# One-hot, map, taps, a copy and the convolution's tiling rearranged in a fused graph-attention-convolution kernel

### What is the reference?

```python
x = x + silu(batchnorm(hypergraph_conv(groupnorm(x))))  # incidence: distance between tokens < 16
t = tokens(x)
n = layernorm(t)
t = t + softmax(n @ n.T) @ n                            # one head over 256 tokens of 32 channels
u = layernorm(t)
w = straight-through one-hot of softmax(log_weights + gumbel)      # 4 experts
for i, frac in enumerate((1, 2, 4, 8)):                 # only the chosen expert has weight
    ui = u[:, :256 // frac]
    s_i = causal_conv(ui, 16 spectral filters phi, +/- sign) mixed by M_phi_plus, M_phi_minus (32 x 32 each)
    s_i += sum over 3 lags of shifted(ui) @ M_u[i]
t = t + sum_i w_i * s_i
```

### What was edited?

1. POOL makes the one-hot in front of its wait for the exponential, with a signal of its own.
2. VectorE makes vert in front of rw, and TensorE multiplies it in front of the first mix; one more mix product comes behind the product with the batch statistics.
3. The taps of the first pair are cut into four quarters of two steps each. They take the places of the fillers in the first layer norm: in front of the product with silu, in front of the variance, in front of `turn_rows` and in front of the scores. The centring of x comes in front of them all. ScalarE copies the second half of the mix only behind its load of the Exp table; the high part of quarter 1 moves from ScalarE to VectorE, that of quarter 3 from VectorE to ScalarE; x1 moves behind the low part of quarter 1.
4. VectorE, not ScalarE, copies the attention's product to o_sb; the low parts of quarters 2 and 3 come behind wo, t2 behind the copies of v2.
5. PA is 2 instead of 4. A step shifts by 8 tokens and has 64 stationary columns; for each step one matmul writes partitions 0 to 63 (images 0 and 2) and one writes partitions 64 to 127 (images 1 and 3), each with up to 256 moving columns. yb has half the columns, and the back products take 64 columns each.

The diff, cut to its core:

```diff
-PA = P // C
+PA = 2
+NP = P // (C * PA)
...
+            pool.wait_ge(sem("fmax"), 1)
+            pool.tensor_scalar(onehot, ranked, fmax, 1.0, ALU.is_equal, ALU.mult).then_inc(sem("onehot"), 1)
             pool.wait_ge(sem("expl"), 1)
...
-            link(pool.tensor_scalar(onehot, ranked, fmax, 1.0, ALU.is_equal, ALU.mult))
+            pool.wait_ge(sem("onehot"), 1)
...
+            mixed(0)
             act.wait_ge(sem("halves"), 1)
...
             tables(ACT.Exp)
+            mixed(1)
             g_high(0)
-            g_high(1)
...
-            act.wait_ge(sem("av"), B)
-            act.activation(o_sb[:, :], chainA[:, 0:T], ACT.Copy).then_inc(sem("o"), 1)
             tables(ACT.Sqrt)
+            g_high(3)
...
+            pe.wait_ge(sem("weight_in"), 16)
+            pe.wait_ge(sem("vert"), 1)
+            pe.matmul(convps, sml[:, P_WT:P_WT + P], vert[:, :], start=False, stop=True).then_inc(sem("conv_psum"), 1)
             pe.wait_ge(sem("m_in"), 16)
             pe.wait_ge(sem("rw"), 1)
             mix(0, 0)
...
+            mix(0, 1)
             mix(1, 0)
             mix(1, 1)
+            pe.matmul(quad[:, 0, 0:T], cst[:, CENTER:CENTER + P], x_sb[:, :], start=True, stop=False)
...
-            taps((0, 1))
-            pe.matmul(quad[:, 0, 0:T], cst[:, CENTER:CENTER + P], x_sb[:, :], start=True, stop=False)
-            keep_busy(quad[:, 2, :], WARM_SILU)
+            taps((0, 1), 0, 2)
             pe.wait_ge(sem("silu"), 1)
...
-            keep_busy(quad[:, 2, :], WARM_XM)
+            taps((0, 1), 2, 4)
             variance(1)
-            keep_busy(quad[:, 2, :], WARM_STD)
+            taps((0, 1), 4, 6)
             pe.wait_ge(sem("rstd"), 1)
             turn_rows(chainA, rstd, "rstdc_psum")
-            keep_busy(quad[:, 2, :], WARM_Z)
+            taps((0, 1), 6, EG)
...
-                    mm = pe.matmul(acc[:, :, lag:HT], g[:, s, :, :].rearrange("p e a -> p (e a)"),
-                                   v2[:, part, :, begin + lag:begin + HT],
...
+                    for j in range(NP):
+                        acc = gbank[half][64 * j:64 * j + 64, 0:T].rearrange("p (b t) -> p b t", t=HT)
+                        mm = pe.matmul(acc[:, :, lag:HT], g[:, s, :, :].rearrange("p e a -> p (e a)"),
+                                       v2[:, part, j:B:NP, begin + lag:begin + HT],
...
-                    for b in range(B):
-                        mm = pe.matmul(backbank[half][32 * b:32 * b + 32, begin:HT * half + HT],
+                    for b in range(B // NP):
+                        mm = pe.matmul(backbank[half][64 * b:64 * b + 64, begin:HT * half + HT],
...
+            dve.wait_ge(sem("vert_psum"), B)
+            dve.wait_ge(sem("rdegc"), 1)
+            dve.tensor_tensor(vert[:, :], quad[:, 0, 0:T], rdegc[:, :], ALU.mult).then_inc(sem("vert"), 1)
             settle()
...
+            g_high(1)
             g_low(0)
...
+            dve.wait_ge(sem("av"), B)
+            dve.tensor_copy(o_sb[:, :], chainA[:, 0:T]).then_inc(sem("o"), 1)
...
+            g_low(2)
+            g_low(3)
```

More of the change, by code:

```diff
@@ L51 @@
 WARM_EDGES = 448
-WARM_START, WARM_SILU, WARM_STD, WARM_Z, WARM_XM = 9, 2, 2, 1, 1
+WARM_START, WARM_STD, WARM_Z, WARM_XM = 9, 2, 1, 1
 def stu_hybrid_kernel(nc, x, consts, small, mfilt, phi, mu, out):
@@ L135, in stu_hybrid_kernel @@
         v2 = sb("v2", [P, 2, B, T], F16)
-        yb = sb("yb", [P, B, T])
+        yb = sb("yb", [P, B // NP, T])
         res = sb("res", [P, T])
@@ L205, in _ @@
             link(pool.tensor_tensor(lrec, lsum, minus, ALU.pow))
-            pool.wait_ge(sem("fmax"), 1)
             link(pool.tensor_scalar(soft, expl, lrec, 0.0, ALU.mult, ALU.add))
-            link(pool.tensor_scalar(onehot, ranked, fmax, 1.0, ALU.is_equal, ALU.mult))
+            pool.wait_ge(sem("onehot"), 1)
             link(pool.tensor_tensor(wts, onehot, soft, ALU.subtract))
@@ L292, in _, with mixed @@
             act.activation(rdegc[:, :], gbank[1][:, 0:T], ACT.Copy).then_inc(sem("rdegc"), 1)
-            for n in range(2):
+            def mixed(n):
                 act.wait_ge(sem(f"mix_psum{n}"), 2)
@@ L354, in turn_rows, with taps @@
                             mm.then_inc(sem(signal), 1)
-            def taps(pair):
-                for e in range(EG):
+            def taps(pair, first=0, last=EG):
+                for e in range(first, last):
                     for n in pair:
@@ L455, in _ @@
             mix(0, 0)
[L456 to L459, removed]
             pe.wait_ge(sem("bnst"), 1)
@@ L530, in convolve @@
             def convolve(half, g, part, steps, first=False, last=False):
-                acc = gbank[half].rearrange("p (b t) -> p b t", b=B)
                 for s in steps:
@@ L535, in convolve @@
                     lag = max(0, -begin)
-                    mm = pe.matmul(acc[:, :, lag:HT], g[:, s, :, :].rearrange("p e a -> p (e a)"),
-                                   v2[:, part, :, begin + lag:begin + HT],
[L538 to L541, removed]
+                    for j in range(NP):
+                        acc = gbank[half][64 * j:64 * j + 64, 0:T].rearrange("p (b t) -> p b t", t=HT)
+                        mm = pe.matmul(acc[:, :, lag:HT], g[:, s, :, :].rearrange("p e a -> p (e a)"),
+                                       v2[:, part, j:B:NP, begin + lag:begin + HT],
+                                       start=(first and s == steps[0]), stop=(last and s == steps[-1]),
+                                       skip_group_check=True)
+                        if last and s == steps[-1]:
+                            mm.then_inc(sem("stu_psum"), 1)
             def steps(half, zero_last=False):
@@ L701, in _ @@
             dve.tensor_scalar(rw[:, :], cst[:, REP_K:REP_K + P], sc_m, wsp, ALU.mult, ALU.mult).then_inc(sem("rw"), 1)
-            dve.wait_ge(sem("vert_psum"), B)
-            dve.wait_ge(sem("rdegc"), 1)
-            dve.tensor_tensor(vert[:, :], quad[:, 0, 0:T], rdegc[:, :], ALU.mult).then_inc(sem("vert"), 1)
             mark(dve.tensor_scalar(gamma2, sml[:, P_GAMMA:P_GAMMA + 1], 0.5, None, ALU.mult))
@@ L731, in _ @@
                                      op0=ALU.add, op1=ALU.mult).then_inc(sem("silu"), 1)
-            dve.wait_ge(sem("silu"), 1)
-            dve.tensor_tensor(x1[:, :], silu[:, :], x_sb[:, :], ALU.add).then_inc(sem("x1"), 1)
             dve.wait_ge(sem("sq"), 1)
@@ L745, in _ @@
             g_low(1)
+            dve.wait_ge(sem("silu"), 1)
+            dve.tensor_tensor(x1[:, :], silu[:, :], x_sb[:, :], ALU.add).then_inc(sem("x1"), 1)
             dve.wait_ge(sem("exp"), B)
@@ L751, in _ @@
             dve.reciprocal(rden[:, 1, :], den[:, 1, :]).then_inc(sem("rden"), 1)
-            g_low(2)
+            dve.wait_ge(sem("av"), B)
+            dve.tensor_copy(o_sb[:, :], chainA[:, 0:T]).then_inc(sem("o"), 1)
             dve.wait_ge(sem("o"), 1)
@@ L756, in _ @@
             dve.tensor_tensor(wo[:, :], gbank[1][:, 0:T], o_sb[:, :], ALU.mult).then_inc(sem("wo"), 1)
-            dve.wait_ge(sem("wo"), 1)
-            dve.tensor_tensor(t2[:, :], wo[:, :], x1[:, :], ALU.add).then_inc(sem("t2"), 1)
-            g_high(3)
+            g_low(2)
+            g_low(3)
             dve.wait_ge(sem("sq"), 2)
@@ L764, in _ @@
             dve.reciprocal(rstd[:, :], std[:, :]).then_inc(sem("rstd"), 1)
-            g_low(3)
             dve.wait_ge(sem("xm"), 2)
@@ L782, in _ @@
                .then_inc(sem("v_dve"), 1)
+            dve.wait_ge(sem("wo"), 1)
+            dve.tensor_tensor(t2[:, :], wo[:, :], x1[:, :], ALU.add).then_inc(sem("t2"), 1)
             dve.wait_ge(sem("mask"), 1)
@@ L786, in _ @@
                 t = slice(HT * half, HT * half + HT)
-                dve.wait_ge(sem("stu_psum"), half + 1)
-                dve.tensor_tensor(yb[:, :, t], gbank[half].rearrange("p (b t) -> p b t", b=B),
-                                  maskp[:, t].unsqueeze(1).broadcast_to([P, B, HT]), ALU.mult).then_inc(sem("stu"), 1)
+                dve.wait_ge(sem("stu_psum"), NP * (half + 1))
+                dve.tensor_tensor(yb[:, :, t], gbank[half][:, 0:T].rearrange("p (b t) -> p b t", t=HT),
+                                  maskp[:, t].unsqueeze(1).broadcast_to([P, B // NP, HT]), ALU.mult).then_inc(sem("stu"), 1)
             dve.wait_ge(sem("t2"), 1)
@@ L792, in _ @@
                 t = slice(HT * half, HT * half + HT)
-                dve.wait_ge(sem(f"back{half}"), B)
+                dve.wait_ge(sem(f"back{half}"), B // NP)
                 dve.tensor_tensor(res[:, t], backbank[half][:, t], t2[:, t], ALU.add).then_inc(sem("res"), 1)
```

### Where does the old version spend its time?

The page is one execution under the profiler, slowest core; times in us unless marked ns, Lnnn a source line. Parts: engine busy times, 40 slices in busy tenths (PEclk is TensorE's granted clock), DMA queues, the critical chain, the costliest instruction groups (busy, mean ns, idle before and its releaser), DMA issues.

```text
span 50.4 us, 1575 instructions
## 1 busy us (share of the span) xinstructions
PE 42.9 (85%) x658; PEld 25.5 (51%) x658; DVE 23.3 (46%) x81; ACT 21.0 (42%) x55; POOL 9.6 (19%) x36
## 2 busy tenths in 40 slices
PE   2999994999879999787999968648999999999910
PEld 1332743564436974436787424226455646548800
DVE  1057629999756460326648775745001400403420
ACT  0664999805222992499895882050003100000000
POOL 4760408880002275000000000430000000000000
PEclk9999999999999999999999999999999999999999
DMA  0599400000000000000000000000000000000011
GB/s 0 145 311 362 142 0 0 0 0 0 13 0 0 0 20 0 0 0 0 0 13 0 0 13 0 0 0 0 0 0 0 7 0 0 13 0 0 0 52 52
DMA packets 1303, 1.44 MB, mean 29 GB/s; under 512 B 272, under 2 KB 1040, under 8 KB 1296
## 3 DMA queue, kind: packets, MB, share of 16 engines
q1 hardware_dynamic: 1008, 1.26, 7.8%
q10 hardware_dynamic: 288, 0.08, 0.7%
HBM read 1.21 MB, written 0.13 MB: 27 GB/s over the span
## 4 chain that ended last, share of the span: by engine, by line
PE 57%; DVE 13%; ACT 9%; issue 7%; POOL 5%; DMA 4%; POOLq 0%; DVEq 0%
PE bank L536 22%; PE bank L362 8%; DMA x_sb<-in_x 4%; PE bank L579 4%; PE bank L350 3%; PE bank L370 3%; PE quad L527 3%; ACT L252 3%; PE bank L478 2%; PE quad L492 2%; PE bank L503 2%; DVE hgraph L647 2%; POOL h L202 1%; PE quad L469 1%; POOL tiny L205 1%
## 5 line engine op out<-in xcount | busy, mean ns | idle before, releaser
L536 PE MATMUL bank<-v,gh 128*128 128x512 f16 (+7 forms) x48 | 7.5, 317 | 0.0
L536 PEld LDWEIGHTS bank<-v,gh 128*128 128x128 f16 x48 | 4.2, 98 | 3.4 <-issue 0.2
L252 ACT ACT_TABLE_LOAD x4 | 5.1, 1283 | 1.7 <-PEq L852 1.6
L337 PE MATMUL bank<-busy 128*128 128x512 f16 x9 | 4.0, 629 | 0.9 <-DVE busy L613 0.9
L536 PE MATMUL bank<-v,gl 128*128 128x512 f16 (+7 forms) x24 | 3.8, 317 | 0.8 <-DVE v L775 0.8
L362 PE MATMUL bank<-phis,mst 32*32 32x64 f32 x256 | 4.2, 289 | 0.0
L788 DVE TENSOR_TENSOR yb<-bank,maskp 128x512 f32<-128x512 f32 x2 | 1.4, 690 | 5.9 <-PE bank L536 5.9
L362 PEld LDWEIGHTS bank<-phis,mst 32*32 32x32 f32 x256 | 3.7, 110 | 0.5 <-issue 0.5
L647 DVE TENSOR_SCALAR hgraph<-quad,thr 128x256 f16<-128x256 f32 x8 | 3.4, 471 | 0.4 <-PE quad L392 0.4
L337 PE MATMUL quad<-busy 128*128 128x512 f16 x10 | 3.3, 381 | 0.0
L536 PEld LDWEIGHTS bank<-v,gl 128*128 128x128 f16 x24 | 2.0, 98 | 2.4 <-issue 1.1
(11 more groups left out here) (171 smaller groups left out, 77.3 us busy)
## 6 DMA issues: line engine op xcount, KB each, us to landing
m_sb<-in_mfilt SPq DMA_DIRECT2D x1, 512.0 KB, 3.6
cst<-in_consts SPq DMA_DIRECT2D x1, 271.0 KB, 3.8
x_sb<-in_x SPq DMA_DIRECT2D x1, 128.0 KB, 2.1
phi_sb<-in_phi SPq DMA_DIRECT2D x1, 128.0 KB, 2.5
out<-res SPq DMA_DIRECT2D x2, 64.0 KB, 1.5
sml<-in_small ACTq DMA_DIRECT2D x1, 64.0 KB, 2.6
mu_sb<-in_mu SPq DMA_DIRECT2D x1, 64.0 KB, 3.5
sml<-in_small ACTq DMA_DIRECT2D x1, 12.0 KB, 2.3
```

The lines of the kernel that those rows point to most:

```text
L252: act.activation(spare[:, len(loads) - 1:len(loads)], eps[:, 0:1], func)
L337: pe.matmul(dst, busy[:, 0:1].broadcast_to([P, P]), busy[:, 0:1].broadcast_to([P, 512]), start=True, stop=True)
L536: mm = pe.matmul(acc[:, :, lag:HT], g[:, s, :, :].rearrange("p e a -> p (e a)"), v2[:, part, :, begin + lag:begin + HT], start=(first and ...
```

### How long did it take before?

| | us |
|---|---|
| median of 3 runs | 52.59 (52.2 to 52.71) |
| the profiled execution | 52.18 |
| its span, first to last instruction | 50.4 |
| PE (TensorE) busy | 42.9 (85%) |
| VectorE, ScalarE, POOL busy | 23.3, 21.0, 9.6 |

### What happened to the run time?

The edit saved 3.3% of the run time.

| | us |
|---|---|
| before, median of 6 runs | 52.55 (52.08 to 52.71) |
| changed kernel, median of 6 runs | 50.91 (50.41 to 51.46) |
| ratio | 0.9668, 95% interval 0.9622 to 0.9714 |

By the ratio the change saves 1.74 us, 3.3%; between the medians it is 1.64. The forecast was 50.8. In some executions of either kernel the granted clock falls for a while and they take longer: the ratios leave these out, the medians and ranges here hold them.

What follows compares the result with a forecast made beforehand. TensorE carries most stretches, at its rate in the convolution, badly ordered in the first norm. Terms: -0.96 + 0.0 - 0.76 = -1.72, giving 50.46 from the profiled 52.18, 50.87 from median 52.59; forecast 50.8, range 49.9 to 52.1.

Steps and rivals of the forecast that it cites:

- One-hot: Graph part: POOL delivers weights some 0.4 earlier, but VectorE's reciprocal waits for edge sums; 0, between 0 and -0.2.
- Convolution: Convolution on halves: 11.1 us against 11.06 before, change taken as 0.0, bounds -0.2 and +0.8.
- side by side: Convolution: each step's two 64-column matmuls run at the same time, so a full step takes 0.109 us.
- rival (a): Convolution: weight loads bound the short steps at 53 ns; +0.8, 51.6 us; chance 0.14.
- First norm: First layer norm: silu's product no longer queues behind taps; squares -1.03, 0.05 charged for one gap, scores 0.98 earlier.
- Second taps: Second pair of taps: quarter 0's low part comes later; 0.15 lost, out of 0 to 0.25.
- Copy on VectorE: Second norm: copy costs +0.03, but squares no longer wait for the Sqrt table load, -0.16.
- map: Graph part, map ahead of the mix: vert waits for its matmuls and comes no earlier; 0, bound -0.1.
- tail: Behind the convolution: half-size multiply and half the back-product waves; -0.76, bounds -0.45 and -0.85.
- (c): Convolution: the two halves load weights one after another, 106 ns a step; +4.6, about 55.4 us; chance 0.05.
- (b): First norm's gain is lost again through missed gaps or later second taps; -0.96 becomes -0.4, 51.4 us; chance 0.13.
- (d): The clock falls to its lower level when the fillers go; 51.8 us or more; chance 0.05.

Runs made afterwards that it cites:

- again: The changed kernel run once more with nothing edited, for a trace with an even clock: 50.63 us, ratio to before 0.9635.
- conv_alone: The kernel before with only the convolution, mask and back products on 64-column halves: 51.94 us, ratio to before 0.9898.
- undo_onehot: The changed kernel with POOL's one-hot back behind the exponential: 51.17 us, ratio to before 0.9727.
- undo_map: The changed kernel with rw and the first mix ahead of vert and its product again: 50.66 us, ratio to before 0.9657.
- filled: The changed kernel with one 512-column filler between the first quarter of the taps and silu's product: 50.49 us, ratio to before 0.9639.
- undo_copy: The changed kernel with o copied by ScalarE before its table load, quarter 3's high part on VectorE, low parts 2 and 3 where before: 50.80 us.
- undo_conv: The changed kernel with the convolution, mask and back products of before (PA = 4): 51.40 us, ratio to before 0.9799.
- onehot_alone: The kernel before with only the one-hot moved ahead of POOL's wait for the exponential: 52.05 us, ratio to before 0.9943.
- bare: The changed kernel without the three fillers of the second layer norm: 52.51 us (51.62 to 53.4), ratio to before 0.9893.
- taps_alone: The kernel before with only part 3, quarters of the taps and the order of the copies: 51.97 us, ratio to before 0.9887.
- early_phis: undo_onehot with POOL's phis product moved ahead of its wait for the exponential: 50.84 us, ratio to before 0.9711.
- reordered: filled with the graph part's order changed around the last edge sums: 50.35 us, ratio to before 0.964.

### Why was the prediction right, and where its steps were not?

The time came out at 50.91 for 50.8, but two terms failed and cancelled in part, so some of the nearness is luck.

**One-hot, forecast 0, measured -0.30 alone and +0.5 when undone: the failed step.** The prediction argued that the reciprocal of the degrees waits for edge sums behind hb's product, whatever POOL does. That holds in an execution like the profiled one: with the weights late and no delay of wsum, the front took 10.65 before, with them early 10.67 in again. It fails in two ways. First, "VectorE could use at most that" left out what else POOL runs at that moment: wsum and phis start 60 ns apart in before, and in conv_alone and undo_onehot wsum then takes 0.69. Second, hb's product does not always stand where the one profile showed it: it starts at 9.79 in before and between 9.55 and 10.25 in the other traces that keep its place. The front depends on how long the first matmuls (graph distances, 16 matmuls) take, and that varies from execution to execution. The prediction read the mean clock of 0.999 as 2.4 GHz throughout, but these matmuls start at half that rate (last section).

| trace | first 16 matmuls | weights | wsum | x landing to end of vert |
|---|---|---|---|---|
| changed kernel's first profile, undo_map | 1.17 | early | 0.22 | 10.39 |
| filled | 1.22 | early | 0.22 | 10.39 |
| undo_copy | 1.55 | early | 0.23 | 10.54 |
| again | 1.79 | early | 0.23 | 10.67 |
| undo_conv | 1.96 | early | 0.23 | 10.95 |
| onehot_alone | 2.03 | early | 0.24 | 10.98 |
| bare | 2.11 | early | 0.23 | 11.05 |
| taps_alone, early_phis | 1.17 | late | 0.22 | 10.63 |
| before | 1.66 | late | 0.22 | 10.65 |
| conv_alone | 1.17 | late | 0.69 | 11.09 |
| undo_onehot | 1.72 | late | 0.69 | 11.09 |

Where these matmuls are quick, the late weights are the path and cost 0.24. Where they are slow, lateness costs nothing. The meeting sets 11.09 in either case, and slow first matmuls alone come near that. The profile of before lay where the one-hot is worth next to nothing: its 10.65, with first matmuls of 1.66, stands between the 10.54 at 1.55 and the 10.67 at 1.79 with early weights. The runs of before that lie higher can be those with the meeting or those with slow first matmuls; none of them was profiled, so this is open.

The Trainium skill, "SBUF — State Buffer", Who interferes with whom, says that VectorE and GpSimd share one pair of ports as an exclusive lock, and that a VectorE instruction with two inputs in SBUF contends with a GpSimd instruction that reads SBUF. The traces agree: either wsum takes 0.69 and ends 0.02 behind phis, or phis takes 0.64 instead of 0.61. Which of the two loses can't be told from the recorded starts: wsum's is 0.06 earlier in before, taps_alone, conv_alone and undo_onehot alike.

**Convolution, forecast 0.0, measured +0.21: a mis-sized term.** The main choice, side by side, was right, and the short steps do have a floor. The rows of again, at instants that let single matmuls be seen (first start and form of what is still running):

```profile
34.23 0.45 PE L541 MATMUL bank<-v,gl 128*64 128x48 f16 x8
...
34.26 0.45 PE L541 MATMUL bank<-v,gl 128*64 128x32 f16 x6
...
34.29 0.42 PE L541 MATMUL bank<-v,gl 128*64 128x16 f16 x5
...
34.73 0.52 PE L541 MATMUL bank<-v,gl 128*64 128x256 f16 x6
...
34.84 0.52 PE L541 MATMUL bank<-v,gl 128*64 128x256 f16 x6
```

Full steps follow at 0.11 (34.73, 34.84), as taken from the earlier trace rows. The shortest steps follow at 0.03; by the unrounded starts in the trace 31 ns, where the prediction names 28 and its 0.23 is the sum for 26. In the first stretch (gl) the two halves of a step don't start together but 31 ns apart, which it pays once at its end; in the second (gh) they start 3 to 4 ns apart. The difference of the two rows, 0.18, is made of: 0.04 that the prediction's own 11.1 - 11.06 held and its "0.0" rounded away, 0.10 for six ramps with a floor of 31 (0.33 instead of 0.23), and 0.03 for the offset: 0.17. The floor is too low for rival (a), where each half's load would take 53 ns: that asked for 11.9 us. That it is the weight load which sets the 31 ns is not shown: each such step holds two loads and two matmuls, and no run varied the one without the other.

The 53 ns are also the estimate by the Trainium skill, "TensorE: Matmul & The Clock Gate", LDWEIGHTS (loading the stationary operand): columns over 1.2 GHz. The steps at 31 ns do not bear it out for 64 columns in f16, although the record of such a load is 110 ns long:

```profile
L541 PEld LDWEIGHTS bank<-v,gh x192: 106/110/113, 37.8 to 45.3; 128*64 128x64 f16 x192
```

**First norm, forecast -0.98, measured -1.07.** Right by its mechanism: silu's product waits for silu alone, the squares start 0.12 behind the table load, as read from the earlier trace rows. The 0.05 charged for the tightest gap was not needed (squares to scores 2.97 before, 2.98 in again).

**Second taps, forecast +0.15, measured +0.26.** Its upper bound, 0.25, was the right value: nothing else held them, and the row says so (DVE gl L615).

**Copy on VectorE, forecast -0.13, measured -0.11; map 0 and 0; tail -0.76 and -0.79.** All by their mechanisms. The single terms of the tail can be read off: yb 0.42, last add 1.22 behind its start.

**Base and sum.** The terms behind vert sum to -1.72 in the forecast and -1.50 in the traces; the one-hot supplies the missing 0.2 to 0.3. The median as the base, rather than the profiled execution, hid this: the prediction took the distance between the two for scatter, but the tables above show a front of several lengths, and part 1 takes the one with the meeting away, though not those with slow first matmuls.

**Rivals.** (a) and (c) are refuted by the 31 ns. (b) did not come: 0.11 of its 0.56. (d) did not come in the median, but its mechanism is real. In the first profiled execution of the changed kernel, 51.46 us, the clock fell as the scores began (21.82 to 25.23 at the lower level), and their 16 matmuls took 2.10 instead of 1.17 (by microsecond, TensorE's busy time third, the granted clock behind the five engines):

```profile
21.00:22.00 1.00, 0.91 (x40) 0.63 (x40) 0.51 (x2) 0.99 (x4) 0.00 (x0) 0.91 0.00 0
22.00:23.00 1.00, 1.00 (x12) 0.99 (x13) 0.99 (x2) 0.58 (x2) 0.00 (x0) 0.50 0.00 0
```

bare shows that fillers hold the clock in the second norm. In the first norm the record points the same way: without fillers there, the mean granted clock is below 0.97 in 9 of 47 executions (bare left out), with before's fillers in 3 of the 59 whose clock is recorded. Where in the execution it fell only one of these traces shows. One filler does not always prevent it: filled had no such execution among 6, but reordered, with the same filler, had one among 5 (51.18, clock 0.964).

### What carries over to other kernels?

Before an off-path edit is costed at zero, look at what else runs on the neighbouring engine in that instant, and at whether the path that covers it has the same length in every execution: one profile shows one cell of several. Waits filled with real work save time only if the work's result isn't due sooner elsewhere; here a quarter of the gain (0.26 of 1.07) came back as a later low part. Tiles that halve the partial sums can pay in what follows them (here the mask and the back products, -0.79) even when the matmuls themselves lose a little.

### What did the hardware show that was not expected?

- A VectorE operation of 128x4 took 0.69 us instead of 0.22 when a POOL product of 128x256 (0.61) began 60 ns after it. With the same 60 ns in before and taps_alone it took 0.22 and the POOL product 0.64; with 180 ns between the starts (9.45 and 9.63) it took 0.23.
- At the start TensorE runs at half rate, and the profile's clock column doesn't show it: seven fillers of 512 columns follow each other by 0.427 us, (3.19 - 0.63) / 6, which is 0.83 ns a column, 1.2 GHz; a full convolution step shows 0.109 for 256, 0.43 ns a column. The column reads 1.00 there, but the packed trace has no clock record at all before the rate doubles: the first begins at 5.04 us in filled and at 6.20 in again. That moment differs between executions of almost the same instructions, and with it the first matmuls: in the eight traces whose first record begins between 5.04 and 6.91 they take from 1.22 to 2.11 us, longer the later it is. What decides the moment is open. In again and in filled:

```profile
1.74 3.19 PE L341 MATMUL bank<-busy 128*128 128x512 f16 x7
4.86 1.79 PE L383 MATMUL quad<-h 32*128 32x256 f32 x16
```

```profile
4.86 1.22 PE L383 MATMUL quad<-h 32*128 32x256 f32 x16
```

- Two column halves that share nothing start 31 ns apart in the convolution's first stretch and 3 to 4 ns apart in its second, though in both a full step takes 0.109 us, the time of one half. What makes the difference is open.
